# New call orders on every engine in two attention stages, and side loads spread over more steps

**Profiler page.** One profiled execution on the slowest core, in us unless ns is written; L12 is line 12 of the kernel. 1 busy time (PEld: TensorE's weight loads), 2 busy tenths in 40 slices (PEclk: granted clock), 3 DMA queues, 4 the chain that ended last, 5 costly groups with the idle time before them and its releaser, 6 DMA issues. The chain is left out here.

```text
span 408.3 us, 9607 instructions; the slowest of 8 cores (405.0 to 408.3 us)
## 1 busy us (share of the span) xinstructions
PE 375.1 (92%) x3001; PEld 254.0 (62%) x3001; DVE 338.3 (83%) x1137; ACT 320.2 (78%) x836; POOL 228.8 (56%) x293
## 2 busy tenths in 40 slices
PE   3977999969999999999799988999988999999887
PEld 1343555535555656564476755788766877778776
DVE  3895988858899888898783788999998999999784
ACT  4796788848896877788952589879999899999832
POOL 2594054442334553255551779898777788869520
PEclk9998999999999999999999999999999999999999
DMA  7435156683455764354650110111100111012101
GB/s 185 124 72 146 24 153 154 121 183 93 122 144 122 186 162 108 112 139 121 157 129 27 27 37 17 34 35 41 28 22 21 35 35 35 6 33 48 41 8 39
DMA packets 43573, 33.93 MB, mean 83 GB/s; under 512 B 13782, under 2 KB 35972, under 8 KB 43524
## 3 DMA queue, kind: packets, MB, share of 16 engines
q1 hardware_dynamic: 39008, 24.67, 24.3%
q0 software_dynamic: 4096, 8.40, 8.9%
q10 hardware_dynamic: 420, 0.26, 0.3%
HBM read 11.28 MB, written 0.59 MB: 29 GB/s over the span
## 5 line engine op out<-in xcount | busy, mean ns | idle before, releaser
L189 POOL DMA_DIRECT2D prob<-spun x128 | 69.7, 552 | 105.5 <-DVE spun L916 103.6
L870 DVE CUSTOM_DVE_ANT_0 biased<-sc_ps,dist 128x512 f32<-128x512 f32 x128 | 84.6, 684 | 22.1 <-PE sc_ps L332 19.0
L395 PE MATMUL o_ps<-PT,V 128*64 128x512 f32 x128 | 62.2, 609 | 5.4 <-DMA prob<-spun 5.4
L395 PE MATMUL o_ps<-prob,V 128*64 128x512 f32 x128 | 62.4, 610 | 0.0
L651 ACT ACTIVATE spun<-biased,negmax 128x512 f32<-128x512 f32 x64 | 46.0, 720 | 8.6 <-DVE negmax L870 8.6
L2117 ACT ACTIVATE w_prob<-w_biased,w_negmax 128x128 f32<-128x128 f32 x128 | 49.6, 392 | 3.1 <-DVE w_negmax L2429 3.0
L651 ACT ACTIVATE prob<-biased,negmax 128x512 f32<-128x512 f32 x64 | 45.7, 717 | 0.3 <-DVE negmax L870 0.2
L1457 POOL TENSOR_TENSOR w_prob<-w_prob,w_rinv 128x512 f32<-128x512 f32 x32 | 33.2, 1040 | 22.6 <-DVE w_rinv L2438 22.5
L681 ACT ACTIVATE PT<-pt_ps 128x512 f32<-128x512 f32 x64 | 37.3, 589 | 10.5 <-PE pt_ps L356 10.4
L916 DVE STREAM_TRANSPOSE spun<-spun 128x512 f32<-128x512 f32 x64 | 41.9, 686 | 0.6 <-ACT spun L651 0.4
L2429 DVE CUSTOM_DVE_ANT_0 w_biased<-w_s_ps,mask,w_rn 128x128 f32<-128x128 f32 x128 | 37.0, 346 | 1.8 <-PE w_s_ps L1694 1.2
(11 more groups left out here) (230 smaller groups left out, 1022.6 us busy)
## 6 DMA issues: line engine op xcount, KB each, us to landing
prob<-spun SPq DMA_DIRECT2D x128, 64.0 KB, 3.0
prob<-spun POOLq DMA_DIRECT2D x128, 64.0 KB, 2.7
Rs<-r_rows SPq DMA_DIRECT2D x32, 128.0 KB, 3.1
w_V_even<-w_V SPq DMA_DIRECT2D x28, 128.0 KB, 2.3
r_rows<-rinvT SPq DMA_DIRECT2D x64, 1.0 KB
xnT<-in_L_ffn_wqkv_dram SPq DMA_DIRECT2D x3, 256.0 KB, 3.2
spare_third<-in_L_ffn_wqkv_dram SPq DMA_DIRECT2D x3, 256.0 KB, 3.1
l_w<-in_L_ffn_w_dram SPq DMA_DIRECT2D x2, 341.0 KB
```

The lines of the kernel that those rows point to most:

```text
L189: engine.dma_start(moved[b * BLK:(b + 1) * BLK, (g + 1) % 2, :, a * P:(a + 1) * P], spun[a * BLK:(a + 1) * BLK, g % 2, :] .rearrange("r (k ...
L395: ins = nc.tensor.matmul(o_ps[ROWS[h], :], V[:, k, c:c + DH], turned_rows, start=(k == 0), stop=(k == NT - 1))
L870: nc.vector.tensor_tensor_reduce(out=biased[:, n % BIASED, :], in0=sc_ps[:, n % SC_BANKS, :], in1=dist[:, c:c + S], scale=slope(head), sca ...
```

**Old kernel.**

- time, median of 3 (lowest to highest): 410.13 us (408.35 to 410.44)
- profiled execution: its time: 411.13 us
- its span, slowest core (all cores): 408.3 us (405.0 to 408.3)
- PE busy: 375.1 us (92%), 3001 matmuls
- DVE busy: 338.3 us (83%)
- ACT busy: 320.2 us (78%)
- POOL busy: 228.8 us (56%)
- DMA packets: 43573, of them 13782 under 512 B

**Reference program.**

```python
x = L0_attn_x                                   # (16, 512, 128), float32
x = x + attn(_layernorm(x), ...)                # 16 heads of 64, 512 x 512 scores, ALiBi bias
x = x + ffn(_layernorm(x), ...)                 # DEPTH = 2 layers of the block below

def attn(x):                                    # "global stage"
    xn = layer_norm(x, ln_gamma, ln_beta)
    q, k, v = heads(xn @ Wq), heads(xn @ Wk), heads(xn @ Wv)
    att = einsum('bhid,bhjd->bhij', q, k) / 8 + alibi_bias
    p = softmax(att)
    return merge(einsum('bhij,bhjd->bhid', p, v)) @ Wo

def layer(x):                                   # "local stage", 8 heads of 64, window 64
    h = shift_token(x)
    q, k, v = split(h @ wqkv)
    q, k = rotary_xpos(l2norm(q) * q_scale, l2norm(k) * k_scale)
    x = x + merge(local_attention(q, k, v)) @ wo     # own window and the one before
    h = layernorm(shift_token(x)) * ln_g + ln_b
    a, g = split(h @ w1 + b1)
    return x + (a * gelu(g)) @ w2 + b2
```

**Patch.** Every engine's list of calls is reordered, in the global and in the local stage. No arithmetic is added or removed. In the global stage's list of TensorE the rounds are cut differently: the loops now end with the first two mixes of their own step, and the second two mixes stand next to the scores of the next step. VectorE turns the blocks of a step before the last bias of that step. A spare table load (Sqrt) moves to the end of ScalarE's list. The side loads, 37 in ten parts of four, become 35 in twelve parts: the four rope loads first, then 11 parts dealt from the narrow ones and the wide ones in turn. The scales of both layers come in one load per kind instead of one per layer.

TensorE, the loops of the global stage:

```diff
             for K in range(3, 9):
-                next_keys(K - 1)
-                turn(K - 1, 2)
-                turn(K - 1, 3)
-                mix(K - 1, 0)
-                mix(K - 1, 1)
-                next_values(K - 1)
                 next_scores(K + 1, 0)
                 next_scores(K + 1, 1)
-                turn(K, 0)
-                turn(K, 1)
-                next_queries(K)
                 mix(K - 1, 2)
                 mix(K - 1, 3)
+                turn(K, 0)
+                next_queries(K)
+                turn(K, 1)
+                turn(K, 2)
                 next_scores(K + 1, 2)
                 next_scores(K + 1, 3)
+                next_keys(K)
+                turn(K, 3)
+                mix(K, 0)
+                mix(K, 1)
+                next_values(K)
             for K in range(9, 13):
-                next_keys(K - 1)
-                turn(K - 1, 2)
-                turn(K - 1, 3)
-                mix(K - 1, 0)
-                mix(K - 1, 1)
-                next_values(K - 1)
                 next_scores(K + 1, 0)
                 next_scores(K + 1, 1)
                 output_tokens(K - 1)
                 turn(K, 0)
                 turn(K, 1)
                 next_queries(K)
+                next_scores(K + 1, 2)
+                next_scores(K + 1, 3)
                 mix(K - 1, 2)
                 mix(K - 1, 3)
-                next_scores(K + 1, 2)
-                next_scores(K + 1, 3)
...
+                next_keys(K)
+                turn(K, 2)
+                turn(K, 3)
+                mix(K, 0)
+                mix(K, 1)
+                next_values(K)
...
```

ScalarE and VectorE, the loops for K of 3 to 8:

```diff
             for K in range(3, 9):
-                next_exponential(K, 2, 0)
                 take_turned(K - 1, 3)
-                next_exponential(K, 3, 0)
                 next_values(K - 1)
-                next_exponential(K + 1, 0, 1)
-                copy_next_queries(K)
-                take_turned(K, 0)
-                next_exponential(K + 1, 1, 1)
-                next_exponential(K + 1, 0, 0)
-                next_exponential(K + 1, 1, 0)
-                take_turned(K, 1)
-                next_exponential(K + 1, 2, 1)
-                copy_next_keys(K)
-                take_turned(K, 2)
-                next_exponential(K + 1, 3, 1)
...
                 next_exponential(K, 3, 0)
                 next_exponential(K + 1, 0, 1)
+                next_exponential(K + 1, 1, 1)
                 take_turned(K, 0)
                 copy_next_queries(K)
                 next_exponential(K + 1, 0, 0)
+                take_turned(K, 1)
                 next_exponential(K + 1, 1, 0)
                 next_exponential(K + 1, 2, 1)
                 copy_next_keys(K)
                 next_exponential(K + 1, 3, 1)
                 take_turned(K, 2)
+                next_exponential(K + 1, 2, 0)
...
             for K in range(3, 9):
-                next_bias(K, 3, 0)
-                next_turn_in_blocks(K, 1)
-                next_turn_in_blocks(K, 2)
-                next_turn_in_blocks(K, 3)
-                next_bias(K + 1, 0, 1)
-                next_bias(K + 1, 1, 1)
-                next_bias(K + 1, 0, 0)
+                scale_mixed(K - 1)
                 next_bias(K + 1, 1, 0)
-                invert(K)
                 next_turn_in_blocks(K + 1, 0)
                 lower_next_queries(K)
-                scale_mixed(K - 1)
                 next_bias(K + 1, 2, 1)
+                next_turn_in_blocks(K + 1, 1)
                 next_bias(K + 1, 3, 1)
                 next_bias(K + 1, 2, 0)
                 lower_next_keys(K)
+                next_turn_in_blocks(K + 1, 2)
+                next_turn_in_blocks(K + 1, 3)
+                next_bias(K + 1, 3, 0)
+                next_bias(K + 2, 0, 1)
+                invert(K + 1)
+                next_bias(K + 2, 1, 1)
+                next_bias(K + 2, 0, 0)
```

The local stage's lists change in the same manner on TensorE, ScalarE, VectorE and GpSimd; one passage of TensorE's:

```diff
             hidden(1, 0)
             turn_queries(7, v_copied, 9)
-            turn_probs(6, 0, pt_copied, 12)
+            hidden(1, 1, h_added, 6)
             turn_keys(7, k_sined, 9)
-            hidden(1, 1, h_added, 6)
+            turn_probs(6, 1, pt_copied, 13)
             project_queries(9, qT_ready, 8)
             project_keys(9, kT_ready, 8)
             hidden(1, 2, hid_ready, 4)
-            turn_probs(6, 1, pt_copied, 13)
+            mix(6, oT_ready, 6)
             scores(7, biased_done, 56)
+            down(1, hid_ready, 5)
             turn_queries(8, q_sined, 10)
-            mix(6, oT_ready, 6)
-            down(1, hid_ready, 5)
             turn_keys(8, k_sined, 10)
```

The side loads:

```diff
+        scl = sb("scl", [P, 2, DEPTH, DH])
...
-        rope_loads, stack_loads = [], [(mask[:], c_mask)]
+        rope_loads = [(layers[0].rope[:, j], c_rope[:, j]) for j in range(NT)]
+        narrow = [(scl[:, n], v.rearrange("(o i) d -> o i d", o=1).broadcast_to([P, DEPTH, DH]), rope_loaded)
+                  for n, v in enumerate((q_scale, k_scale))]
+        wide = [(mask[:], c_mask, stack_loaded)]
         for i, l in enumerate(layers):
...
+            wide += [(l.wo[:], wo[i].rearrange("(c p) d -> p c d", p=P), stack_loaded), (l.w1[:], w1[i], stack_loaded),
+                     (l.w2[CH[NC - 1][1]:CH[NC - 1][1] + 1, NC - 1, :], b2[i:i + 1, :], stack_loaded)]
+            narrow += [(l.gb[:, 0:1], column(ln_g[i]), stack_loaded), (l.gb[:, 1:2], column(ln_b[i]), stack_loaded)]
...
-        side_loads = [(to, of, rope_loaded) for to, of in rope_loads]
-        side_loads += [(to, of, stack_loaded) for to, of in stack_loads]
-        per = -(-len(side_loads) // (NPAIR + NT))
-        parts = tuple(tuple(side_loads[i:i + per]) for i in range(0, len(side_loads), per))
+        steps = NPAIR + NT - 1
+        parts = (tuple((to, of, rope_loaded) for to, of in rope_loads),) + \
+            tuple(tuple(narrow[i::steps] + wide[i::steps]) for i in range(steps))
```

More of the change, by code:

```diff
@@ L473, in _ @@
             next_scores(1, 1)
-            next_keys(0)
             turn(0, 0)
             turn(0, 1)
-            turn(0, 2)
+            next_keys(0)
             next_scores(1, 2)
             next_scores(1, 3)
+            next_values(0)
+            turn(0, 2)
             turn(0, 3)
-            next_values(0)
+            next_queries(1)
+            next_scores(2, 0)
+            next_scores(2, 1)
             mix(0, 0)
             mix(0, 1)
-            next_scores(2, 0)
-            next_queries(1)
-            next_scores(2, 1)
+            mix(0, 2)
             turn(1, 0)
-            mix(0, 2)
+            next_keys(1)
             turn(1, 1)
+            mix(0, 3)
+            next_scores(2, 2)
+            next_scores(2, 3)
             turn(1, 2)
[L491 to L494, removed]
             next_values(1)
@@ L576, in _ @@
             output_pair(0)
+            turn(15, 0)
             output_pair(1)
+            turn(15, 1)
             output_pair(2)
             output_pair(3)
-            turn(15, 0)
-            turn(15, 1)
+            turn(15, 2)
             output_pair(4)
-            output_pair(5)
-            turn(15, 2)
             turn(15, 3)
@@ L709, in _ @@
             exponential(0, 2, 1)
+            copy_values(2, pt_ps[:, 1, :])
+            copy_values(3, pt_ps[:, 0, :])
+            exponential(0, 3, 1)
+            exponential(0, 2, 0)
             copy_next_queries(0)
[L711 to L714, removed]
             exponential(0, 3, 0)
@@ L789, in _ @@
                 take_turned(K, 2)
-            next_exponential(13, 2, 0)
+                next_exponential(K + 1, 2, 0)
+            for K in range(9, 13):
+                take_turned(K - 1, 3)
+                next_values(K - 1)
+                next_exponential(K, 3, 0)
+                next_exponential(K + 1, 0, 1)
+                next_exponential(K + 1, 1, 1)
+                next_exponential(K + 1, 0, 0)
+                next_exponential(K + 1, 1, 0)
+                split_weights(K + 1)
+                copy_next_queries(K)
+                take_turned(K, 0)
+                next_exponential(K + 1, 2, 1)
+                take_turned(K, 1)
+                next_exponential(K + 1, 3, 1)
+                copy_next_keys(K)
+                take_turned(K, 2)
+                next_exponential(K + 1, 2, 0)
+            next_exponential(13, 3, 0)
+            next_exponential(14, 0, 1)
             take_turned(12, 3)
             copy_next_queries(13)
-            next_exponential(13, 3, 0)
-            next_exponential(14, 0, 1)
             next_exponential(14, 1, 1)
+            next_exponential(14, 0, 0)
             take_turned(13, 0)
-            next_exponential(14, 0, 0)
-            split_weights(14)
[L799 to L804, removed]
+            next_exponential(14, 1, 0)
+            next_exponential(14, 2, 1)
+            take_turned(13, 1)
+            next_exponential(14, 3, 1)
+            copy_next_keys(13)
+            next_exponential(14, 2, 0)
+            split_weights(14)
             take_turned(13, 2)
```

(232 more changed lines are left out.)

637 lines of the change are left out of this document (296 added, 341 removed).

**Outcome.** Run time went down by 2.4%.

| | before | after |
|---|---|---|
| time, median (lowest to highest) | 410.28 us (408.35 to 413.67) | 400.25 us (399.50 to 401.63) |
| ratio after / before, 95% interval | | 0.9764 (0.9730 to 0.9798) |
| profiled execution: its time, span of the slowest core | 411.13, 408.3 us | 400.51, 398.7 us |
| spans of the eight cores | 405.0 to 408.3 us | 396.7 to 398.7 us |
| PE busy, matmuls | 375.1 us, 3001 | 371.6 us, 3001 |

The change takes 2.36% (10 us by the medians) where 3.8 us was forecast.

The account below looks back on a forecast made before the run. The prediction took TensorE to bound the global stage and no engine alone the local stage. It summed 410.1 - 3.4 - 1.0 + 0.6 = 406.3 us, range 401.5 to 411.0.

Parts of the forecast that it names:

- one wait of 3.4 us: Global stage: TensorE's longest wait on block moves ahead of a mix, ending at 85.14 us; counted as gone, 3.4 us less.
- 1.0 on exponentials and maxima: Global stage: of 3.9 us of such waits, 1.0 counted as gone, as mix(K-1, 2..3) now stands ahead of turn(K, 0).
- the other wait on blocks: Global stage, 20 to 210 us: the second TensorE wait on block moves ahead of a mix, counted as staying.
- groups of calls: Loop for K of 3 to 8: ten groups instead of nine, about 0.1 us a switch, adding 0.6 us.
- the mask, an output weight and two columns: Global stage: side loads the sync queue issued in one step just before the 3.4 us wait's end at 85.14 us.
- set to 0 with 3 us either way: Local stage: the reorder removes no instruction; swaps of neighbours gain in one place and lose in another; 0, 3 us either side.

**Why the prediction was too small.**

The direction was right and the size was wrong: 3.8 us less was forecast, 10 us (2.36%, interval 2.0 to 2.7) was measured, outside the range of 401.5 to 411.0 us.

**The main cause of the gain is the new order of the calls in the global stage, above all in its first three steps.** With the new lists of TensorE, ScalarE and VectorE up to the scores of step 3 alone, the kernel took 405.82 us, 4.5 us less (interval 2.7 to 6.2); with the new lists of the whole global stage alone it took 402.98 us, 6.7 us less (5.0 to 8.4). The new side loads alone took 1.35 us off (0.3 to 2.4), the new lists of the local stage alone 0.8 us, too little to measure (interval -0.7 to 2.3). These parts add up to 8.9 of about 10 us; what is missing lies within their intervals.

1. **The start was left out of the sum.** The forecast looked at the loops for steps 3 to 12 and at one wait of 3.4 us. Yet 3.4 us of the mean span went before the first mix of step 3, up to which both lists make the same calls. Three things add up to it, by the traces of the eight cores. TensorE idles 1.3 us less: the wait before the first mix of step 0, for its moved blocks, falls from 0.95 to 0.05 us in the mean, as a projection and scores of step 2 now stand ahead of it, and the waits for the maxima of the scores fall from 2.6 to 1.7 us, while a new wait of 0.6 us for an exponential comes in. TensorE changes kind of matmul 7 times less, about 1.2 us at the price of point 4. And four of eight cores had spent 3.4 us at the lower clock level (1.2 instead of 2.4 GHz), where a PV matmul of 0.59 us took up to 1.06; at half speed that costs an estimated 1.7 us on each, 0.9 us in the mean (4/8 x 1.7). The granted clock of 0.91 from 20 to 40 us stood in the profile before. With the new start it is 1.00 in that stretch on every core. Why four cores kept the clock under the old list, though TensorE idled 4.6 to 4.8 us on them from 14 to 45 us and 3.0 to 4.6 us on the other four, stays open.

2. **The waits were undercounted.** On the slowest core TensorE waited 9.6 us from 20 to 210 us. Of these the forecast took 3.4 on moved blocks and 1.0 on exponentials and maxima as gone, and let the other wait on blocks stay. The waits fell to 2.6 us: 7.0 went from one slowest core to the other, and in the mean of the cores TensorE's idle time from 14 us to the end of the global stage fell by 5.0 us (8.4 to 3.4).

3. **The wait of 1.7 us for an exponential had a cause that the diff names.** A spare Sqrt stood between two exponentials; it costs a table load of 1.28 us, and the next exponential another. The change moves it behind the last exponential. Moved alone, it took 1.8 us off (interval 0.4 to 3.1). The forecast counted 1.0 us for this wait and all others of its kind together, and gave it to the order of mix and turn. The Trainium skill, page ScalarE: Activation LUTs, section What ACT_TABLE_LOAD costs, states about 1283 ns for a load, which the trace shows as 1.28 us, and a drain of about 1380 ns beside it. The trace does not show that drain: the load begins 0.02 us after the end of the instruction before it, so here the switch costs 1.3 us.

4. **The switches were counted wrongly, so a gain was booked as a cost.** The forecast counted groups of calls (nine became ten a step) and added 0.6 us. A step of the loop for steps 3 to 8 takes 11.29 to 11.30 us in both kernels where nothing is waited for, so the tenth group costs nothing. What costs time is a change between three kinds of matmul: scores on 64 rows, PV on 64 columns, and full width. Projections and transposes are both full width and follow each other freely; putting PV and scores side by side saves such a change. In this count a step of the loop has seven before and seven after, and the whole global stage has 110 instead of 122. With 20 changes added to the changed kernel, by one transpose between two PV calls in ten steps, the time went from 400.25 to 404.33 us and the global stage grew by 3.4 us, 0.17 us a change. So the 12 fewer are worth an estimated 2 us, with the opposite sign of the forecast's term. The Trainium skill, page TensorEngine Tiling (Array Packing), section Key Properties, says that changing the tiling mode drains TensorE; the price of 0.17 us a change measured here fits that.

5. **The wait for blocks was rightly expected to go, but for the wrong loads.** The forecast blamed the mask, an output weight and two columns. These are issued after the awaited moves, from 81.34 us on, when the first three of the sync queue's moves had already landed, 6.0 to 6.3 us after their issue. With the new side loads alone the wait was gone and 1.35 us was gained; with the new call order alone it stayed on three of eight cores. With the old side loads the sync queue's moves of this step land after 4.0 to 5.2 us in the means of five traces, with the new ones after 3.1 to 3.4 us in three. So the old side loads are the cause; which of them stays open. The four broadcast loads of the scales, issued just ahead of the moves, are the likely ones, but they were not moved by themselves. The 3.4 us was the worst core of one execution, the mean of its cores 2.0, and three other kernels with the old side loads and loops had 0.4 to 0.6.

6. **The local stage was set to 0 with 3 us either way, and that holds**: 0.8 us in the mean of the cores.

The terms add up: 5.0 us of idle time, 2.0 for 12 changes of kind and 1.1 for the clock (five of eight cores, the fifth at 83 us in step 4) make 8.1 of the 8.5 us by which the global stage ends earlier (220.3 to 211.8 us in the mean), and the local stage adds 0.8. The idle time is measured, the other two are estimates, worked out as in points 1 and 4.

**What to carry to other kernels.**

Where an engine shows as busy throughout, compare the starts of its instructions, and count the changes between kinds of matmul, not the groups: a call order that sets like beside like gains without a wait going away. Read the first and the last steps of a pipelined loop as stages of their own; here its ends gave more than its loops. Search a diff for a call that needs another function table between exponentials, and look at what is issued just ahead of transfers that the critical engine awaits: the landing times show what it costs them.

**What the hardware showed beyond expectation.**

- A change of kind on TensorE costs 0.17 us (3.4 us for 20), and it appears almost wholly as busy time: the idle time grew by 0.3 us.
- 64 KB moves by the sync queue landed after 4.0 to 5.2 us in the means of five traces where four broadcast loads of 32 KB each were issued just ahead of them, up to 6.3 us on the worst core, and after 3.1 to 3.4 us in the means of three traces with other loads ahead.
- The lower clock came, between 20 and 40 us, to 22 of 32 cores in four kernels with the old start and to none of 32 in four with the new one, though from the kernel before to the changed one the idle time from 14 to 45 us fell only from 4.2 to 2.7 us in the mean.
